# Last stage scheduled by expert units, Pool's two-input operations moved or folded away, one table for exp and log

**Profiler page.** One profiled execution on the slowest core, in us unless ns is written; L12 is line 12 of the kernel. 1 busy time (PEld: TensorE's weight loads), 2 busy tenths in 40 slices (PEclk: granted clock), 3 DMA queues, 4 the chain that ended last, 5 costly groups with the idle time before them and its releaser, 6 DMA issues.

```text
span 985.0 us, 14194 instructions
## 1 busy us (share of the span) xinstructions
PE 837.3 (85%) x4630; PEld 460.4 (47%) x4630; DVE 741.1 (75%) x1561; ACT 633.2 (64%) x1113; POOL 497.0 (50%) x794
## 2 busy tenths in 40 slices
PE   5599999999988988897796999999848479978886
PEld 4123332323222222222474877877634257767774
DVE  6887888888888868872585888878668668956771
ACT  2067788888867866686584777777626726454662
POOL 3805282828265755355552177775766055752211
PEclk9679999999999989897798999999958779888997
DMA  7736354646446473102115266676260000000000
GB/s 241 158 110 200 84 181 104 185 98 191 94 143 155 130 173 112 55 28 107 53 38 180 83 242 238 221 243 207 87 235 17 17 1 1 0 1 13 21 22 33
DMA packets 45477, 110.78 MB, mean 112 GB/s; under 512 B 7886, under 2 KB 20814, under 8 KB 40086
## 3 DMA queue, kind: packets, MB, share of 16 engines
q1 hardware_dynamic: 39245, 97.92, 33.4%
q0 software_dynamic: 4992, 10.36, 3.0%
q10 hardware_dynamic: 1167, 1.60, 0.5%
HBM read 57.65 MB, written 51.03 MB: 110 GB/s over the span
## 4 chain that ended last, share of the span: by engine, by line
PE 44%; DVE 20%; POOL 15%; issue 10%; ACT 8%; DMA 2%; ACTq 1%; POOLq 0%; SPq 0%; DVEq 0%
PE PS L1087 10%; POOL yd L1303 9%; DVE mx L895 9%; PE PS L1076 7%; PE PS L1057 4%; ACT E L801 3%; PE PS L1039 2%; PE PS L320 2%; PE PS L322 2%; PE PS L321 2%; PE PS L1024 1%; ACT ov L807 1%; PE PS L2430 1%; PE PS L2433 1%; PE PS L2431 1%
## 5 line engine op out<-in xcount | busy, mean ns | idle before, releaser
L895 DVE TENSOR_REDUCE mx<-PS 128x2 f32<-128x1024 f32 x256 | 305.6, 1220 | 63.8 <-PE PS L1057 63.1
L801 ACT ACTIVATE E<-PS 128x512 f32<-128x512 f32 x512 | 274.5, 599 | 65.8 <-PE PS L1076 63.4
L1076 PE MATMUL PS<-Q,K 51*128 51x512 bf16 x512 | 166.5, 398 | 12.1 <-ACT E L801 10.1
L1057 PE MATMUL PS<-K,Q 48*128 48x512 bf16 x512 | 140.8, 409 | 27.0 <-DVE mx L895 26.6
L1087 PE MATMUL PS<-E,V 128*9 128x512 f32 x1024 | 139.8, 619 | 0.1
L1303 POOL DMA_INDIRECT yd<-yt,goes x92 | 96.7, 1051 | 41.7 <-issue 23.1
L1076 PEld LDWEIGHTS PS<-Q,K 51*128 51x128 bf16 x512 | 37.3, 95 | 161.9 <-ACT E L801 98.8
L513 POOL DMA_INDIRECT xs<-HT,pos x64 | 63.8, 997 | 79.5 <-ACT E L801 46.1
L1467 DVE TENSOR_TENSOR Gl<-Gf,Gh 128x512 fp32r<-128x512 f32 x117 | 86.0, 749 | 23.2 <-ACT Gh L1338 20.8
L1332 ACT ACTIVATE Gf<-PS,WR 128x512 f32<-128x512 f32 x92 | 63.5, 690 | 38.7 <-PE PS L322 37.9
L2341 DVE SCALAR_TENSOR_TENSOR cb<-ye,gt,cb 128x128 f32<-128x128 f32 x224 | 65.5, 366 | 0.0
(11 more groups left out here) (420 smaller groups left out, 1872.9 us busy)
## 6 DMA issues: line engine op xcount, KB each, us to landing
WR<-wsd SPq DMA_DIRECT2D x23, 1028.0 KB, 5.1
xs<-zero SPq DMA_DIRECT2D x8, 2112.0 KB, 7.3
wsd<-wsp SPq DMA_DIRECT2D x8, 1024.0 KB, 4.1
HT<-xs SPq DMA_DIRECT2D x23, 264.0 KB, 4.6
dqk<-SPL SPq DMA_DIRECT2D x30, 192.0 KB, 2.8
Q<-dqk SPq DMA_DIRECT2D x14, 384.0 KB, 5.7
K<-dqk SPq DMA_DIRECT2D x14, 384.0 KB, 8.8
stage<-in_w SPq DMA_DIRECT2D x9, 516.0 KB, 5.5
```

The costliest lines, as they stand in the source:

```text
L801: e.activation(E[:, m % 4, n % 4], PS[:, bank["exp", n], :], ACT.Exp).then_inc(*k.inc("exp", n))
L895: e.tensor_reduce(mx[:, 2 * s % 96:2 * s % 96 + 2], PS[:, o:o + 2, :], AX.X, ALU.max, negate=True).then_inc(*k.inc("max", s))
L1057: return e.matmul(PS[:, o + n % 2, :], Q[r, b % 3, h // 2, qt * P:(qt + 1) * P], K[r, b % 3, h // 2, :], start=True, stop=True)
L1076: e.matmul(PS[:, o, :], K[r, b % 3, h // 2, kt * P:(kt + 1) * P], Q[r, b % 3, h // 2, :], start=True, stop=True).then_inc(*k.inc("exp_mm", n))
```

**Timings so far.**

| what | value |
|---|---|
| median of 3 runs | 993.64 us (991.72 to 994.01) |
| profiled execution, its own time | 986.78 us |
| its span | 985.0 us |
| busy in the span: PE, DVE, ACT, POOL | 837.3, 741.1, 633.2, 497.0 us |
| last stage, 797 to 822 us: PE, DVE, ACT, POOL busy | 17.66, 15.15, 12.20, 19.86 us of 25 |
| 847 to 876 us | 24.05, 20.10, 14.60, 19.99 us of 29 |
| 876 to 905 us | 23.24, 19.90, 12.52, 9.12 us of 29 |
| 905 to 934 us | 26.48, 21.53, 18.78, 8.65 us of 29 |
| 960 to 985 us | 15.14, 2.96, 5.34, 4.53 us of 25 |

**Computes.**

```python
# h = layernorm(x)*(1+c)+s before each of the two calls
def _selective_ssm(x, ...):                       # first call
    ...
    dA = jax.nn.softplus(delta) * A
    A_bar = jnp.exp(dA)
    taylor = 1.0 + dA / 2.0 + dA * dA / 6.0
    B_bar_scale = jnp.where(jnp.abs(A) < eps, taylor, (A_bar - 1.0) / A_safe)
    _, h = jax.lax.associative_scan(combine, (A_bar, B_bar_scale * B_in), axis=1)
    y = C * h @ Wout + b_out
def _forward(x, ...):                             # second call
    xc = jax.nn.silu(pointwise(depthwise_conv(x)))
    x1 = x + jnp.transpose(xc, (0, 2, 1))
    logits = jnp.einsum('bsd,ed->bse', x1, router_w) + router_b
    rw = gates of the two best of 8 experts
    ye = jax.nn.silu(jnp.einsum('bsd,eod->bseo', x1, expert_w) + expert_b)
    moe_out = einsum('bsd,od->bso', einsum('bse,bseo->bso', rw, ye), out_w) + out_b
    h = _rmsnorm(x1 + moe_out, norm_w)
    ff = gelu(einsum('bsd,hd->bsh', h, ff_down_w) + ff_down_b)
    return h + einsum('bsh,dh->bsd', ff, ff_up_w) + ff_up_b
# x = x + ga * ssm(h);  x = x + gb * _forward(h)
```

**Modification.** In the scan stage |z| comes from ScalarE, max(z, 0) from one VectorE operation, and the polynomial is regrouped with two more columns of cv; one table that has exp and ln is loaded by hand, and Silu's table is loaded at the end of that stage. FUG and DG are made there, EWl too. The first four y products are added to batch 0 alone first. The meeting after the scan stage is gone. In the last stage x1 = sx + Hd is on VectorE, the shift of x by gb * ff_up_b is gone from Pool: rows 64 to 127 of ff are 1/64 and the same rows of FUG hold gb * ff_up_b, and the up weights, four copies scaled by 1/4 before, are one copy in rows 0 to 31 with zeros in 32 to 63. The loops of TensorE and ScalarE run over units, the output product has bank 7 for itself and the others rotate over three banks instead of four.

```diff
-         ("fuT", 128), ("fubB", 128)]
+         ("fuT", 128)]
-        "fuT": np.tile(I["L1_ffn_ff_up_w"].T, (4, 1)), "fubB": rows(I["L1_ffn_ff_up_b"]),
+        "fuT": np.concatenate([I["L1_ffn_ff_up_w"].T, z(32, P), rows(I["L1_ffn_ff_up_b"])[0:64]], 0),
-        LNG = {0: (0, 4), 1: (4, 12), 2: (12, NT)}
+        LNG = {0: (0, 4), 1: (4, 12), 2: (12, 20), 3: (20, NT)}
...
# scan stage, ScalarE
                 next_weights(4)
+                next_weights(0)
                 out_weights()
+                e.preload_act_table_set("natural_log_exp_and_others")
+                k.wait_ge("tp0", NB - 2)
+                k.wait_ge("tp1", NB - 1)
+                e.activation(T(1), TP[:, 0], ACT.Abs, bias=b5[:, 0:1]).then_inc(*k.inc("zabs"))
...
-                next_weights(0)
                 next_weights(2)
                 next_weights(3)
+                next_weights(5)
                 k.wait_ge("scan")
                 e.activation(Th[:], T(10), ACT.Copy).then_inc(*k.inc("ch"))
+                e.activation(scr[:, 3:4], half[:, 0:1], ACT.Silu)
# scan stage, VectorE
-                e.tensor_scalar(T(0), TP[:, 0], b5[:, 0:1], None, ALU.add).then_inc(*k.inc("v"))
+                e.tensor_scalar(T(0), TP[:, 0], b5[:, 0:1], 0.0, ALU.add, ALU.max).then_inc(*k.inc("v"))
+                low_weights()
                 k.wait_own("v")
-                e.scalar_tensor_tensor(T(1), T(0), -1.0, T(0), ALU.mult, ALU.max).then_inc(*k.inc("zabs"))
-                low_weights()
                 k.wait_ge("sp_l")
-                e.scalar_tensor_tensor(T(4), T(0), 0.0, T(3), ALU.max, ALU.add).then_inc(*k.inc("delta"))
+                e.tensor_tensor(T(4), T(0), T(3), ALU.add).then_inc(*k.inc("delta"))
...
+                for t in range(4):
+                    k.wait_ge("y_mm", t)
+                    e.tensor_tensor(X[:, t, :], X[:, t, :], PS[:, YB[t], 0:P], ALU.add).then_inc(*k.inc("y0"))
+                    k.wait_own("y0")
+                    m = e.bn_stats(stats[:, t, :], X[:, t, :])
+                m.then_inc(*k.inc("bn", "g", 0))
# last stage, Pool
-                def x1(b):
-                    k.wait_ge("sx", b)
-                    e.tensor_tensor(X1[:, b], sx[:, b % 2], Hd[:, b % 3, 2:514], ALU.add).then_inc(*k.inc("x1s", b))
-                def shift(b):
-                    k.wait_ge("z_a", "d", b)
-                    e.tensor_tensor(xtiles(b), xtiles(b), GF[:, b:b + 1, :].to_broadcast([P, 4, P]), ALU.add).then_inc(
-                        *k.inc("xg", b))
...
# last stage, ScalarE
-                e.activation(scr[:, 3:4], half[:, 0:1], ACT.Silu)
                 hidden(0)
+                silu(0)
                 z(1)
-                silu(0)
                 x1h(0)
-                for p in range(NP + 6):
-                    if p in front:
+                for u in range(UNITS + 10):
+                    p = u // 2
+                    if u and u % 2 == 0 and p in front:
                         hidden(front[p])
...
+                    for lag, step in ((7, turned), (11, norm), (12, hr), (13, gelu)):
+                        now, b = due(u, lag)
+                        if now:
+                            step(b)
+                    if u < UNITS:
+                        expert(u)
...
# last stage, VectorE
+                for p in range(NP + 7):
+                    if p % 2 == 0 and 0 <= p // 2 - 4 < NB:
+                        final(p // 2 - 4)
...
                     if 1 <= p <= NP:
+                        if p - 1 in front:
+                            x1(front[p - 1])
                         combine(p - 1)
...
-                    if p % 2 and 0 <= p // 2 - 3 < NB:
-                        final(p // 2 - 3)
# last stage, TensorE
-                    if len(uses) >= 4:
-                        k.wait_ge(*uses[-4])
-                    bank[what, b] = 4 + len(uses) % 4
+                    if b == 0 and what in FIRST:
+                        bank[what, b] = FIRST[what]
+                        return bank[what, b]
+                    if len(uses) >= 3:
+                        k.wait_ge(*uses[-3])
+                    bank[what, b] = 4 + len(uses) % 3
...
+                for u in range(UNITS + 12):
+                    p = u // 2
+                    if u and u % 2 == 0 and p in front:
                         zt(front[p])
+                    for lag, step in ((8, out), (12, hr), (13, fd), (15, fo), (7, ct)):
+                        now, b = due(u, lag)
+                        if now:
+                            step(b)
+                    if u < UNITS:
+                        expert(u)
+                    if u == 0:
+                        zt(front[0])
+                    if u % 2 == 0 and p - 1 in front:
                         route(front[p - 1])
+                    if u % 2 and p in front:
                         pw(front[p])
...
-            if 1 <= st <= 3:
+            if 1 <= st <= 2:
                 end_stage(e, k, st, LAST[i])
                 meet(e, k, st)
```

More of the change, by code:

```diff
@@ L54 @@
     tensor_copy = tensor_reduce = tensor_scalar = tensor_tensor = tensor_tensor_scan = op
-    matmul = transpose = dma_start = indirect_dma_start = drain = nop = op
+    matmul = transpose = dma_start = indirect_dma_start = drain = nop = preload_act_table_set = op
     def value_load(self, *a, **k):
@@ L1453, in state_constants @@
                     e.tensor_tensor(cv[:, 4:5], cv[:, 9:10], cv[:, 7:8], ALU.mult)
[L1454 removed]
+                    e.tensor_tensor(cv[:, 5:6], cv[:, 2:3], cv[:, 3:4], ALU.mult).then_inc(*k.inc("v"))
+                    k.wait_own("v")
+                    e.tensor_scalar(cv[:, 10:11], cv[:, 5:6], 0.5, None, ALU.mult)
+                    e.tensor_scalar(cv[:, 11:12], cv[:, 5:6], cv[:, 5:6], 1.0 / 6.0, ALU.mult, ALU.mult).then_inc(*k.inc("cv"))
                 def halves(n, fc):
@@ L1639, in adaln_kernel @@
         GB1 = sb("GB1", [P, 8, P])
-        GF = GA1[:]
+        FUG = sb("FUG", [P, 8, P])
+        DG = sb("DG", [P, 8, P])
         EWh, EWl = wsp[:, 0:1024], wsp[:, 1024:2048]
@@ L1739, in both, with last_weights @@
                                     ALU.mult).then_inc(*k.inc("ygs", b))
+                def last_weights():
+                    k.wait_ge("p3")
+                    k.wait_ge("gb1")
+                    k.wait_ge("rwp")
+                    e.tensor_tensor(FUG[:], GB1[:], W["fuT"].unsqueeze(1).to_broadcast([P, 8, P]), ALU.mult).then_inc(
+                        *k.inc("fug"))
                 e.memset(Hc[:, :, 0:1], 0.0)
@@ L1756, in pool @@
                 power(5)
+                last_weights()
                 pool_ln_group(e, k, 0)
@@ L1805, in next_weights @@
                         e.activation(rwp[:], rw[:], ACT.Copy).then_inc(*k.inc("rwh"))
+                    if i == 5:
+                        k.wait_ge("gbn")
+                        for b in range(NB):
+                            m = e.activation(DG[:, b], ident, ACT.Copy, scale=cl[:, b:b + 1])
+                        m.then_inc(*k.inc("dg"))
                     if i == 4:
@@ L2099, in ffn1, with due @@
             where = lambda *key: bank.get(key, 4)
+            FIRST = {"zd": 0, "pw": 1, "r1": 2}
+            UNITS = 4 * NB
+            def due(u, lag):
+                b = (u - lag) // 4
+                return (u - lag) % 4 == 0 and 0 <= b < NB, b
             def sp(e, k):
@@ L2158, in pool @@
                 e.memset(Hd[:, :, 0:2], 0.0).then_inc(*k.inc("const", "hd0"))
                 z(0)
+                e.memset(ff[:], 1.0 / 64).then_inc(*k.inc("const", "ff1"))
                 pool_ln_group(e, k, 1)
                 z(1)
-                x1(0)
+                z(2)
                 pool_ln_group(e, k, 2)
-                for p in range(NP + 6):
-                    if p + 1 in front:
+                for p in range(NP + 4):
+                    if p and p + 1 in front:
                         z(front[p + 1])
-                    if p == 0:
-                        e.tensor_tensor(GF, GB1[:], W["fubB"].unsqueeze(1).to_broadcast([P, 8, P]), ALU.mult).then_inc(
-                            *k.inc("gf"))
-                    if p in front:
[L2171 to L2175, removed]
@@ L2176, in pool @@
                     if p % 2 == 0 and 0 <= p // 2 - 2 < NB:
                         rms(p // 2 - 2)
-                    if p % 2 and p // 2 < NB:
-                        shift(p // 2)
+                    if p == 2:
+                        pool_ln_group(e, k, 3)
             def act(e, k):
@@ L2257, in act @@
                 z(1)
-                silu(0)
                 x1h(0)
-                for p in range(NP + 6):
-                    if p in front:
+                for u in range(UNITS + 10):
+                    p = u // 2
+                    if u and u % 2 == 0 and p in front:
                         hidden(front[p])
[L2263 to L2277, removed]
-                        silu(front[p])
[L2279 to L2283, removed]
@@ new lines, in act @@
```

(64 more changed lines are left out.)

55 lines of the change are left out of this document (20 added, 35 removed).

**Estimate beforehand.** The prediction saw TensorE as busiest in the last stage, yet standing still for other engines. Its terms, 5 + 8.5 + 5.8 - 1 = 18.3 us, took 993.6 to about 975 us, range 963 to 988.

**After the run.** Change in run time: -3.0%.

The changed kernel takes 965.55 us (median of 4 runs, 958.38 to 967.80) against 993.83 us for the kernel before beside it (median of 4 runs, 991.72 to 997.52). The ratio is 0.9699, with a 95% interval of 0.9638 to 0.9761. By the medians it is 28.3 us faster. Each ratio in this document is taken from the fast runs of the two kernels and is not the quotient of the two medians, which is 0.9715 here.

What follows compares the result with a forecast made beforehand.

Steps and rivals of the forecast that it cites:

- the opening: Seam of scan and last stage: table load, barrier, batch 0 alone, shorter scan arithmetic and earlier experts together gain 5 us.
- normalisation factors in time by a shorter Pool queue: Last stage: with less work on Pool, ScalarE's 8.5 us wait for two factors between 860 and 960 us goes.
- The 1 us taken back for the longer loop: Last stage: routing waiting for VectorE's sum behind the previous combination, and three rotating banks, cost 1 us.
- The steady part: Last stage: gelu follows its product at once, covered by two expert units; TensorE's 5.8 us of waits for it go.
- The last drain keeps its order and length: End of the last stage, from last expert to store: no change, so no gain counted.
- The scan arithmetic: Scan stage: shorter arithmetic, held back by ScalarE copies queued before Th, gains 0.5 us.
- The stage barrier: Seam: dropping the barrier removes about 0.8 us between the end of the 1.04 us power and the next work.
- batch 0 measured tile by tile: Seam: adding batch 0 and measuring it alone, tile by tile, gains 1.5 us.
- Taking the 1.28 us table load off the path: Seam: a 1.28 us table load leaves the path after the first normalisation.
- The 1 us for the experts going ahead of the second transposes: Seam: placing the experts ahead of the second transposes gains 1 us.
- The rival: Longer loop, about 1.5 us more for each of eight steps, bank waits and lower clock: over 20 us, near 998; slower 0.05.

**Why the time came out as it did.**

The prediction was 975 us with a range of 963 to 988, faster with a chance of 0.90. The measured 965.55 us lies in the range, but the gain was 28.3 us instead of 18.3. That it lies there is in part luck: the largest single term stood on the wrong cause, a shorter drain was left out, and the opening was put too high.

The parts of the kernel are named as follows. VectorE's sixteen sums of two expert units each, the combinations, mark the last stage: the first to the eighth, the eighth to the sixteenth, and from there to the end the drain. The opening is all from the first VectorE operation of the scan arithmetic to the first combination. In these terms the profiled gain was 28.1 us: 2.5 in the opening, 11.8 from the first to the eighth combination, 6.4 from there to the sixteenth and 7.4 in the drain.

The main cause of the measured outcome is the order of the work in the in-order queues of TensorE and ScalarE, together with the output product's own bank. With the old loops and the old banks put back, and every other part of the change kept, these parts took 205.8 us instead of 180.7: 25.1 of the 28.1 us are gone. In timed runs this kernel took 990.48 us against 999.03 us for the kernel before it, a ratio of 0.9937 where the whole change had 0.9699. The other way round, with all of Pool's work put back and the new order and banks kept, it took 185.8 us, so 23.0 of the 28.1 us were still there (974.91 us against 999.03 us in timed runs). The rest of the change, with the old order, is worth 3.0 us by the profile and 8.6 us by the medians.

Point by point:

- The term "normalisation factors in time by a shorter Pool queue", 8.5 us, failed in its cause. ScalarE writes the normalised sum of a batch, hs, only with factors that Pool makes. The prediction took ScalarE's wait for these factors as the price, and Pool's sums, shifts and weights as what made it. With all of that work put back on Pool, the stretch from the first to the eighth combination grew from 63.7 to 67.3 us only, against 75.5 before. With the old loops and banks and a short Pool queue it was 73.6 us. Pool's queue was indeed what held the factors in the longest wait of the kernel before; what the prediction had wrong is that taking this away would bring the time.

  TensorE pays only where its next product waits for hs. In the old loops, four rotating banks with the output product among them made it do so: in the kernel before it stood still for 3.69 us at 861.69 us. With Pool's queue short and the old loops it still stood still once for 3.58 us for hs, though the factors' last long step had ended 5.6 us before ScalarE came to hs: now a gelu with its table loads and a silu stood ahead of hs in ScalarE's own queue. Around this stop the clock fell: 1.00 from 847 to 857 us, 0.68 from 857 to 866 us, still 0.85 from 866 to 881 us, in which TensorE was busy without a gap. Giving the output product a bank of its own took the old loops from 73.6 to 69.5 us; the places and distances by units took the rest. With the gelu alone put behind the silu again the stretch was 66.5 us, but two profiles of equal code differ by 1.6 us there.
- The 1 us taken back for the longer loop, in which TensorE's routing waits for the sum of a batch on VectorE, and for three rotating banks was right as a sign; its size was not measured by itself. TensorE's waits for the sum are 6.3 us in all, at most 1.5 us each, and the clock stays at 0.97. The seven steps from one combination to the next take 8.6 to 9.2 us each save one of 10.5, and none of the 14.2 and 17.5 us steps of before is left.
- The steady part, 5.8 us from the gelu at once behind its product, was right in cause and close in size. From the eighth to the sixteenth combination 6.4 us were measured, and 1.3 us per batch over the three batches in which TensorE does the same work. With the gelu put behind the silu again this stretch alone grew by 8.0 us. In the kernel before, with only the gelu moved ahead of a silu and the last transposes moved forward, it fell from 56.9 to 51.2 us. In the changed kernel TensorE is busy for 50.35 of 50.49 us there, so a further change of order alone can give little in that stretch.
- "The last drain keeps its order and length" failed: it fell from 30.2 to 22.8 us, the term that the sum lacked. The diff has it. With a distance of 7 units the last batch's transposes of the combination stand ahead of the normalised transposes of the batch before; in the old loops they stood behind them, and the last output product began 10.8 us after the last combination's start instead of 7.05 us, so 3.75 us of the 7.4 are order. The rest goes with the clock, 0.73 before and 1.00 after. With this one order put back the drain took 31.6 us at a clock of 0.71. How firm the clock's part is stays open: with the old order and the new banks one drain took 26.6 us at 1.00.
- The opening, 5 us, was mis-sized: 2.5 us measured. The scan arithmetic up to ScalarE's copy of its result, Th, became 1.0 us shorter (0.5 was put down). The stage barrier, put at 0.8 us, had cost nothing to speak of: before, the first normalised tile began 0.37 us after Pool's power operation ended at 798.05 us, after 0.31 us; the 10.7 us that ScalarE idled for the meeting ended with the power in any case. From the start of Th to the start of the power the gain was 0.64 us, where 1.5 us were put down for batch 0 measured tile by tile. Taking the 1.28 us table load off the path gave 0.5 us from the first normalised tile to the hidden tile, since Pool's two tiles and their transposes now bound that path. From the hidden tile to the silu of batch 0 another 1.0 us was gained, as that silu no longer stands behind a tile of the second batch for which ScalarE had waited 3.19 us. From the silu of batch 0 to the first combination 0.7 us was lost; the second batch's hidden tile now stands behind the first expert unit there. The 1 us for the experts going ahead of the second transposes did not come as a gain to the first combination.
- The rival, a loop long enough to cost over 20 us, did not come.

What stays open: how the main cause divides. Between the old loops and banks and the changed kernel lie 25.1 us by the profiles, of which the new banks under the old loops gave 13.9 us; 5.1 of these are the drain, at another clock. In timed runs, on two different chips, the old loops were 11.3 us faster than the kernel before with the new banks and 8.6 us faster with the old ones, by the medians, so the banks alone gave far less there. Open too is which waits made the clock fall from the first to the eighth combination: TensorE stood still there for 11.9 us before and for 3.7 us after, so 8.1 of the 11.8 us are idle time, and its busy time fell by the other 3.7 us with 19 instructions more, at a clock of 0.97 instead of 0.86. Whether the clock falls in the drain in each execution is not known. There is no run of the new loops with the old rotation of banks; by the argument, not by a run, the wait for hs and the copies behind it would wait for each other there.

**What to carry to other kernels.**

When engines wait for one another in turn, first ask of each short operation whose input is ready what stands ahead of it in its own queue: an operation that another engine needs goes ahead of one that waits for that engine. Two such moves, without any other change, gave 10.2 us of 992.44 here. A buffer or bank whose release hangs on a long chain through three engines is better kept out of a rotation with short-lived ones: with the old loops this took a stretch from 73.6 to 69.5 us. The last batch's drain is to be laid out by itself: one order of transposes there was worth 4.6 us up to the last output product. And before a long wait is taken as a price, ask what the waiting engine's result holds up: waits of 10.9 us in all on ScalarE made a stretch only 3.6 us longer.

**What the runs showed of the hardware.**

A short gap of TensorE can cost more than its length. In the kernel before, the full clock of 2.4 GHz was granted in the whole stretch from 847 to 857 us (1.00). TensorE then stood still for 1.25 us ahead of 858.11 us, and the clock was 1.00 from 858.1 to 860.2 us but 0.50, the lower level of 1.2 GHz, from 860.3 to 861.7 us: products of one shape began 0.43 instead of 0.23 us apart. It stood still again for 3.69 us, and the clock was still 0.50 from 865.4 to 870.2 us and 1.00 again from 871 to 873 us. Yet the old loops with the new banks had a clock of 1.00 through a drain with a 2.5 us wait, where the old loops with the old banks had 0.70 behind a wait of 2.55 us. So a gap of this length may or may not be followed by the lower level.

A Pool operation with two inputs can stretch a short VectorE operation beside it. In the kernel before, Pool's product for FUG ran from 837.98 us for 2.38 us, and the VectorE product of 32 elements per partition started at 838.15 us took 2.26 us; the same operation takes 0.19 us in the changed kernel (at 842.56 us).

```profile
837.98 2.38 POOL L2147 TENSOR_TENSOR FUG<-GB,p 128x1024 f32<-128x1024 f32 x1
```

```profile
838.15 2.26 DVE L2321 TENSOR_TENSOR wk<-wk 128x32 f32<-128x32 f32 x1
```

The Trainium skill, "GPSIMD Engine Reference", section 8 "Key points", says that GpSimd shares its SBUF interfaces with VectorE and that they contend where a VectorE instruction has two SBUF inputs; the trace agrees, with 2.26 against 0.19 us. With Pool's work put back, VectorE was busy for 59.98 us from the first to the eighth combination instead of 52.82 us, though it no longer had the seven sums there of 0.69 us each; the stretch grew by 3.6 us only, since VectorE had idle time.

The effect of a place in a queue was larger than expected. The Trainium skill, "PSUM — Partial Sum Buffer", section "Engine vs sequencer instructions", has the queues of ScalarE, VectorE and GpSimd as strictly first in, first out and TensorE's products as starting in program order. The runs agree for ScalarE and TensorE: with the gelu ready but placed behind a silu, ScalarE idled 1.70 us and did the silu first, and in the drain with the transposes in the old order, those whose input was ready stood behind others that waited 3.08 us.
